# Local layers of a one-core model: scores in 64x32 array tiles, feed-forward by features, norms by log, exp and a Newton step

### What is the reference?

```python
def attn_layer(x, Wqkv, qs, ksc, Wo):
    q, k, v = jnp.split(x @ Wqkv, 3, -1)          # each cut into 16 heads of 64
    q = l2norm(q) * qs
    k = l2norm(k) * ksc
    q = q * cos * scale + rotate_half(q) * sin * scale
    k = k * cos * inv + rotate_half(k) * sin * inv
    out = local_attention(q, k, v)                # softmax(8 q k^T, masked) v, in windows
    return out @ Wo

def ffn_layer(x, g, bln, W1, b1, W2, b2):
    xn = (x - mu) / jnp.sqrt(var + 1e-05) * g + bln
    a, gate = jnp.split(xn @ W1 + b1, 2, -1)      # 341 features each
    return a * jax.nn.gelu(gate, approximate=False) @ W2 + b2

for i in range(6):
    x = attn_layer(shift_tokens(x), Wqkv[i], q_scale[i], k_scale[i], Wo[i]) + x
    x = ffn_layer(shift_tokens(x), ln_g[i], ln_b[i], W1[i], b1[i], W2[i], b2[i]) + x
```

### Which lines change?

Scores are made eight heads at a time in tiles of 64 rows and 32 columns, one head and one window of queries each, into both score banks; lowering, exponential and sums then work in these banks, and the probabilities go to SBUF when they are normalised. q is kept without zeros. The feed-forward keeps features on partitions, in chunks of 128, 128 and 85, with the bias as a per-partition operand of GELU and of the multiplication. The norms are clamped on GpSimd, pass through log and exp on ScalarE, and get a Newton step on GpSimd; ScalarE's order has two loads of a named function table per turn. The constants are loaded and built inside the block of the turns, after the first rows are asked for. Every engine's order is new.

```diff
+    TINY, LIFT = 1e-24, 512.0
...
-        qz = [sb(f"qz{i}", [P, PAIRS, SEQ // WIN, 2 * WIN]) for i in range(2)]
+        ln, nw = sb("ln", [P, TPS, 2 * H]), sb("nw", [P, 2 * H])
+        half = sb("half", [P, TPS])
+        qT = [sb(f"qT{i}", [P, PAIRS, SEQ]) for i in range(2)]
...
-        PTz = [sb(f"PTz{i}", [P, BLOCKS, 2, WIN]) for i in range(2)]
+        PTz = [sb(f"PTz{i}", [P, 4, 4, 2, WIN]) for i in range(2)]
...
-        F_BANK = (("normed", 3), ("gate0", 3), ("gate1", 3), ("lin0", 3), ("turn0", 3), ("lin1", 3), ("turn1", 3), ("out", 3))
+        F_BANK = (("normed", 3), ("gated0", 3), ("gated1", 3), ("gated2", 3), ("out", 3))
...
+                attention_rows(0, 0, True)
                 load_qkv(0, 0)
+                constants()
                 load_qkv(0, 1)
+                bias_rows()
                 load_later(0)
+                bias_terms()
...
-                    def scores(g):
...
+                    def scores(G):
+                        if not live:
+                            return
+                        if isinstance(n, int) and n == 0 and G == 0:
+                            pe.wait_ge(tables, TABLES)
+                            pe.wait_ge(zeroed, ZEROED)
+                        pe.wait_ge(qkT_ready, 8 * n + 7 + G)
+                        need(pe, norm_done, GROUPS * n + 2 * G)
+                        for c in range(4):
+                            for hf in range(2):
+                                r, own = D * hf, D * hf + WIN * min(c, 1)
+                                nc.tensor.matmul(ps_s[hf][WIN * c:WIN * c + WIN, :], identb[r:r + D, own:own + WIN],
+                                                 maskb[r:r + D, :, :].unsqueeze(1).to_broadcast([D, 4, 2, 2 * WIN]),
+                                                 start=True, stop=False, skip_group_check=True)
+                        for j in range(4):
+                            for e in range(2):
+                                for c in range(4):
+                                    w, c0 = 4 * (c // 2) + 2 * e + c % 2, (2 * j + e) * 2 * WIN
+                                    for hf in range(2):
+                                        r = D * hf
+                                        ins = nc.tensor.matmul(ps_s[hf][WIN * c:WIN * c + WIN, c0:c0 + 2 * WIN],
+                                                               qT[s][r:r + D, 4 * G + j, w * WIN:w * WIN + WIN],
+                                                               kT[s][r:r + D, 4 * G + j, w * WIN:w * WIN + 2 * WIN],
+                                                               start=False, stop=True, skip_group_check=True)
                         ins.then_inc(scored, 1)
...
-                    def hidden(t, k):
...
-                        if t == 0 and k == 0:
+                    def gated(k):
+                        if not live:
+                            return
+                        if k == 0:
                             pe.wait_ge(xnT_ready, n + 1)
                             pe.wait_ge(later_in, LATER * (layer + 1))
-                        f_free(("gate", "lin")[k] + str(t))
-                        c0 = FF * (1 - k)
...
-
-                    def turn_hidden(t):
...
+                        f_free(f"gated{k}")
+                        rows = FK[k]
+                        for x in range(2):
+                            c0 = FF * (1 - x) + k * P
+                            ins = nc.tensor.matmul(ps_f[0:rows, x * SEQ:x * SEQ + SEQ],
+                                                   W1[:, half_l, c0:c0 + rows].rearrange("p a n -> p (a n)"), xnT[:, :],
+                                                   start=True, stop=True)
+                        ins.then_inc(fw_made, 1)
 
                     def ff_out():
                         if not live:
                             return
-                        pe.wait_ge(hT_ready, 2 * n + 2)
+                        if isinstance(n, int) and n == 0:
+                            pe.wait_ge(biases, 16 * 2)
+                        pe.wait_ge(h_ready, 3 * n + 3)
...
-                            windows = slice(4 * t, 4 * t + 4)
-                            src = src.rearrange("p j (w q) -> p j w q", w=4)
-                            nc.scalar.copy(qz[s][0:D, pairs, windows, 0:WIN], src[0:D])
-                            ins = nc.scalar.copy(qz[s][D:P, pairs, windows, WIN:], src[D:P])
+                            ins = nc.scalar.copy(qT[s][:, pairs, t * P:t * P + P], src)
...
-                        nc.scalar.activation(E[g % 2][:, :], E[g % 2][:, :], ACT.Exp).then_inc(exp_done, 1)
+                        nc.scalar.activation(ps_s[g % 2][:, :], ps_s[g % 2][:, :], ACT.Exp).then_inc(exp_done, 1)
...
-                    def gelu(t):
...
+                    def gelu(k):
+                        if not live:
+                            return
+                        if isinstance(n, int) and n == 0 and k == 0:
+                            act.wait_ge(columns_in, 16 * 6)
+                        act.wait_ge(fw_made, 3 * n + k + 1)
+                        need(act, h_ready, 3 * (n - 1) + k + 1)
+                        rows, l = FK[k], bass.ds(n // SEQS, 1)
+                        nc.scalar.activation(gate[0:rows, k, :], ps_f[0:rows, 0:SEQ], ACT.Gelu, bias=b1[0:rows, 1, k, l]
+                                             ).then_inc(gelu_done, 1)
+
+                    def logs(t):
+                        if not live:
+                            return
+                        act.wait_ge(clamped, 2 * n + t + 1)
+                        nc.scalar.activation(ln[:, t, :], n2[:, t, :], ACT.Ln).then_inc(logged, 1)
+
+                    def roots(t):
+                        if not live:
+                            return
+                        act.wait_ge(logged, 2 * n + t + 1)
+                        need(act, scaled, 8 * (n - 1) + 4 * t + 4)
+                        nc.scalar.activation(rn[:, t, :], ln[:, t, :], ACT.Exp, scale=-0.5).then_inc(seeded, 1)
...
+                def tables_for_exp():
+                    act.preload_act_table_set("natural_log_exp_and_others")
...
-                        need(dve, pt_turned, GROUPS * n + g - 1)
-                        nc.vector.tensor_tensor(E[g % 2][:, :].rearrange("p (h k) -> p h k", h=8),
+                        nc.vector.tensor_tensor(ps_s[g % 2][:, :].rearrange("p (h k) -> p h k", h=8),
...
+                        need(dve, pt_turned, GROUPS * n + g - 1)
+                        nc.vector.tensor_tensor(E[g % 2][:, :].rearrange("p (h k) -> p h k", h=8),
+                                                ps_s[g % 2][:, :].rearrange("p (h k) -> p h k", h=8), den[g % 2][:, :].unsqueeze(2).to_broadcast([P, 8, 2 * WIN]),
...
-                    def multiply(t):
...
+                    def multiply(k):
+                        if not live:
+                            return
+                        if isinstance(n, int) and n == 0 and k == 0:
+                            dve.wait_ge(columns_in, 16 * 6)
+                        dve.wait_ge(gelu_done, 3 * n + k + 1)
+                        need(dve, w2_made, n)
+                        rows = FK[k]
+                        nc.vector.scalar_tensor_tensor(out=hT[0:rows, k, :], in0=ps_f[0:rows, SEQ:], scalar=b1[0:rows, 0, k, layer],
+                                                       in1=gate[0:rows, k, :], op0=ALU.add, op1=ALU.mult).then_inc(h_ready, 1)
...
-                    def norms(t, x):
...
+                    def clamp(t):
+                        if not live:
+                            return
+                        pool.wait_ge(n2_made, 8 * n + 4 * t + 4)
+                        nc.gpsimd.tensor_scalar(n2[:, t, :], n2[:, t, :], TINY, LIFT * LIFT, ALU.max, ALU.mult).then_inc(clamped, 1)
+
+                    def refine(t):
+                        if not live:
+                            return
+                        u = 2 * n + t
+                        pool.wait_ge(seeded, u + 1)
                         pool.sem_inc(pool_alone, 1)
-                        nc.gpsimd.tensor_scalar(n2[:, t, heads], n2[:, t, heads], 1e-24, None, ALU.max).then_inc(clamped, 1)
-                        pool.wait_ge(clamped, u + 1)
-                        nc.gpsimd.tensor_tensor(rn[:, t, heads], n2[:, t, heads], half[:, :], ALU.pow).then_inc(powed, 1)
+                        nc.gpsimd.tensor_tensor(nw[:, :], n2[:, t, :], rn[:, t, :], ALU.mult).then_inc(newton, 1)
+                        pool.wait_ge(newton, 3 * u + 1)
+                        nc.gpsimd.tensor_tensor(nw[:, :], nw[:, :], rn[:, t, :], ALU.mult).then_inc(newton, 1)
+                        pool.wait_ge(newton, 3 * u + 2)
+                        nc.gpsimd.tensor_scalar(nw[:, :], nw[:, :], -0.5, 1.5, ALU.mult, ALU.add).then_inc(newton, 1)
+                        pool.wait_ge(newton, 3 * u + 3)
+                        nc.gpsimd.tensor_tensor(rn[:, t, :], rn[:, t, :], nw[:, :], ALU.mult).then_inc(refined, 1)
```

(201 more changed lines are left out.)

189 lines of the change are left out of this document (51 added, 138 removed).

### What did one profiled run look like?

One profiled execution on the slowest core, in us unless ns is written; L12 is line 12 of the kernel. 1 busy time (PEld: TensorE's weight loads), 2 busy tenths in 40 slices (PEclk: granted clock), 3 DMA queues, 4 the chain that ended last, 5 costly groups with the idle time before them and its releaser, 6 DMA issues. The chain is left out here.

```text
span 4861.8 us, 122904 instructions
## 1 busy us (share of the span) xinstructions
PE 4430.7 (91%) x46344; PEld 3197.1 (66%) x46344; DVE 3621.5 (74%) x6997; ACT 3301.7 (68%) x6248; POOL 3572.1 (73%) x2862
## 2 busy tenths in 40 slices
PE   6888766799389999999999999999999999999996
PEld 4666454677157776777767776777767777677774
DVE  4999845566477877877777877777777778778774
ACT  5777522466167777777777777777777777777774
POOL 1777602211489898899889898898988998898982
PEclk8999978899699999999999999999999999999998
DMA  1000000332111111111111111111111111111111
GB/s 28 14 16 14 16 1 13 58 57 47 57 39 32 39 31 45 48 31 32 38 45 41 40 32 37 46 40 39 32 44 38 42 32 40 44 32 40 31 36 49
DMA packets 184909, 174.62 MB, mean 36 GB/s; under 512 B 127244, under 2 KB 167445, under 8 KB 173464
## 3 DMA queue, kind: packets, MB, share of 16 engines
q1 hardware_dynamic: 181272, 166.56, 14.4%
q10 hardware_dynamic: 3072, 0.40, 0.1%
HBM read 23.91 MB, written 4.22 MB: 6 GB/s over the span
## 5 line engine op out<-in xcount | busy, mean ns | idle before, releaser
L1738 PE MATMUL l_ps_w<-l_Wqkv,l_sT 128*128 128x512 f32 x2304 | 1203.5, 611 | 43.4 <-DVE l_t L2077 40.5
L2228 POOL TENSOR_TENSOR l_qk<-l_qk,l_t 128x512 f32<-128x512 f32 x768 | 973.1, 1272 | 345.3 <-DVE l_t L2077 345.3
L2239 POOL TENSOR_TENSOR l_rn<-l_n,l_half 128x16 f32<-128x16 f32 x384 | 1159.2, 3019 | 32.0
L2248 POOL TENSOR_TENSOR l_qk<-l_qk,l_rn 128x512 f32<-128x512 f32 x768 | 816.0, 1072 | 21.3
L1927 ACT ACTIVATE l_sq<-l_ps_w 128x512 f32<-128x512 f32 x768 | 460.7, 600 | 426.7 <-PE l_ps_w L1738 424.3
L2062 DVE TENSOR_REDUCE l_n<-l_sq 128x8 f32<-128x512 f32 x768 | 504.1, 677 | 22.3 <-ACT l_sq L1927 22.1
L2075 DVE TENSOR_TENSOR l_qk<-l_ps_w,l_ownq 128x512 f32<-128x512 f32 x384 | 263.4, 686 | 343.3 <-ACT l_sq L1927 342.9
L1748 PE MATMUL l_ps_t<-ident,l_qk 128*128 128x128 f32 x3072 | 478.1, 278 | 33.9 <-POOL l_qk L2248 16.3
L1738 PEld LDWEIGHTS l_ps_w<-l_Wqkv,l_sT 128*128 128x128 f32 x2304 | 379.3, 192 | 186.3 <-DVE l_t L2077 67.8
L1748 PEld LDWEIGHTS l_ps_t<-ident,l_qk 128*128 128x128 f32 x3072 | 345.0, 141 | 223.6 <-issue 118.4
L1764 PEld LDWEIGHTS l_ps_s<-l_kT,l_qz 128*64 128x64 f32 x12288 | 425.1, 139 | 29.8 <-issue 1.2
(11 more groups left out here) (289 smaller groups left out, 10091.4 us busy)
## 6 DMA issues: line engine op xcount, KB each, us to landing
l_Vs<-l_V SPq DMA_DIRECT2D x96, 768.0 KB, 5.3
l_Vs<-l_V SPq DMA_DIRECT2D x96, 128.0 KB, 5.3
l_Wqkv<-in_w_qkv_dram SPq DMA_DIRECT2D x12, 768.0 KB, 4.7
m_stack<-m_T SPq DMA_DIRECT2D x192, 32.0 KB, 1.9
a_qs<-a_qs SPq DMA_DIRECT2D x96, 64.0 KB
a_ks<-a_ks SPq DMA_DIRECT2D x32, 192.0 KB
l_xs<-X SPq DMA_DIRECT2D x96, 64.0 KB
l_xf<-X SPq DMA_DIRECT2D x96, 64.0 KB
```

The lines of the kernel that those rows point to most:

```text
L1738: nc.tensor.matmul(ps_w[j % 2][:, :], sT[:, t * P:t * P + P], Wqkv[:, c * CH:c * CH + CH], start=True, stop=True).then_inc(qkv_made, 1)
L2228: nc.gpsimd.tensor_tensor(qk[:, 4 * t + c, :], qk[:, 4 * t + c, :], t2[c % 2][:, :], ALU.add).then_inc(roped, 1)
L2239: nc.gpsimd.tensor_tensor(rn[:, t, heads], n2[:, t, heads], half[:, :], ALU.pow).then_inc(powed, 1)
L2248: nc.gpsimd.tensor_tensor(v, v, rn[:, t, HC * c:HC * c + HC].unsqueeze(2).to_broadcast([P, HC, D]), ALU.mult).then_inc(scaled, 1)
```

### What were the times without the change?

| | before |
|---|---|
| measured time, median of 3 | 4862.38 us |
| the profiled execution's own time | 4863.69 us |
| its span | 4861.8 us |
| TensorE busy (weight loads beside it) | 4430.7 us, 91% (3197.1 us, 66%) |
| VectorE / ScalarE / GpSimd busy | 3621.5 / 3301.7 / 3572.1 us |
| mean granted clock of TensorE | 0.962 |

### What happened to the run time?

Run time went down by 5.1%.

The changed kernel takes 4610.97 us (median of four runs, 4607.71 to 4611.92), against 4860.9 us beside it: a ratio of 0.9486, 95% interval 0.9471 to 0.9501, about 250 us less. The profiled execution's span is 4607.5 us (before 4861.8), the mean granted clock 0.962 in both.

The account below looks back on a forecast made before the run. The prediction took TensorE, fed in a fixed order, to set the step: about 3.0 us less in each of 96 steps (290 us) and about 20 us less setup take 4862 us to 4550, range 4380 to 4740.

Parts of the forecast that it names:

- a step 3.0 us shorter: Local layers, 96 sequence steps: the net of all per-step gains and losses, about 3.0 us a step, 290 us.
- a setup 20 us shorter: Setup block, behind a 68 us stretch in which TensorE idles: it is overlapped, about 20 us less.
- TensorE's list sets the step, and what counts is what it loses: Local layers: TensorE, busy 761.74 of 773 us and fed in fixed order, sets the step; its list's losses and waits count.
- Scores: Score matmuls on TensorE: from about 5.2 us a step to some 3.7, if eight array tiles run mostly together.
- Feed-forward: TensorE's list: bias matmuls and two hidden-row transposes go (1.6 us), columns about 0.3 us dearer; 1.3 us less.
- GpSimd's busy time: Norms on GpSimd: loses 4x3.02 us of `pow`, gains eight small operations, by estimate 9 us less a step.
- that relief: GpSimd's shorter work shortens the rotation's path and takes perhaps 0.3 us of waiting a step off TensorE.
- The slower case: New scores: each short record keeps 34 ns, 256 take 8.8 us, step 2.3 us longer, kernel near 5060 us; chance 0.09.

### Why the prediction came close, and where its steps failed

It said 4550 us (4380 to 4740) from a step 3.0 us shorter, 96 times, and a setup 20 us shorter; 4611 us was measured. A step is one item's passage, from one output projection to the next.

**The main cause.** TensorE's list per step became about 3.0 us shorter. Start to start, scores went from 5.0 to 3.24 us, the feed-forward from 3.8 (0.82 and three times 0.73 for hidden, 0.35 and 0.48 for the two turns of the hidden rows, now gone) to 2.6. In the kernel before, a score group began 1.26 us before the first of these records, a hidden matmul with its bias 0.73 us before the second and a turn 0.35 us before the third; the last two are the other turn and what follows it:

```profile
2309.09 1.12 PE L1738 MATMUL l_ps_w<-l_Wqkv,l_sT 128*128 128x512 f32 x2
...
2321.47 1.02 PE L1738 MATMUL l_ps_w<-l_Wqkv,l_sT 128*128 128x512 f32 x2
...
2326.66 3.74 PE L1807 MATMUL l_ps_o<-l_Wo,l_oT 128*128 128x128 f32 x32
...
2335.34 0.55 PE L1841 MATMUL l_ps_f<-ident,l_gate 128*128 128x128 f32 x3
2335.82 0.34 PE L1792 MATMUL l_ps_o<-l_PTz,l_Vs 128*64 128x64 f32 x4
```

The larger part, 1.75 us, is the scores', and it comes from eight array tiles running together. With the same matmuls ordered so that only two tiles alternate, a record takes 24 ns in place of 11, and the kernel 4828 us: 217 of the 250 us are gone (in that order the scores are 1.7 us a step dearer than in the kernel before). The shorter list could pay only because GpSimd's norms became shorter with it. With `pow` put back into the changed kernel it takes 4896 us, 285 more and slower than before, of which at most 75 are TensorE's lower granted clock (0.97 in place of 0.99). On the kernel before, leaving out half of the scores alone brought 33 us, leaving out the norms' root (a product in place of `pow`) 7, both 108. Each is needed, neither is enough, and their prices do not add up.

**"TensorE's list sets the step, and what counts is what it loses."** This premise failed as a rule for the kernel before. Taking 1.9 us off its list there, by leaving out half of the score matmuls, lowered the step by 0.22 us, because the scaled rows from GpSimd stood right behind (136.6 us of waits in place of 10.0). TensorE's 98% busy share hid a second limit 0.2 us below the first and a third 1.0 us below, at 34.73, which shows when the norms' root is left out as well. The sum held because the change moved these limits too. How much of the step from 34.73 to 32.73 belongs to the feed-forward's form and how much to the new orders was not tried apart.

**Terms.** Scores: from 5.2 to 3.7 us forecast, from 5.0 to 3.24 measured. The forecast 3.7 does not follow from its own premise: 256 records at half of 34 ns are 4.4 us before any mask, which would save at most 0.8 us and not 1.5. That it came near is luck: a record in eight tiles takes 11 ns, a third of the 32 before. Feed-forward: 1.3 us less forecast, about 1.2 measured. GpSimd's busy time: 9 us less forecast, 11 measured (from 685 to 485 us in 773, over 21.5 and 23 steps). What that relief is worth was put too low: 0.3 us of waiting a step, some 30 us, where `pow` put back costs 285. It is a condition of the whole gain and not a small term. The slower case, 34 ns a record whatever its tile, did not occur; its 2.3 us a step also left the masks out of the new scores while the old ones had them.

**Mean against floor.** The floor, the shortest step that repeats, is 32.73 us, 2.99 below 35.72, just as forecast. The mean is 33.44, and this 0.7 us over 88 ordinary steps, some 62 us, is what the prediction lacked. Its source is a stall that no row of the kernel before could show: TensorE stands idle in or right behind a run of short matmuls with no semaphore behind it. The changed kernel's timeline:

```profile
2378.78 0.50 PE L1720 MATMUL l_ps_s<-l_kT,l_qT 64*32 64x64 f32 x28
2380.98 0.27 PE L1720 MATMUL l_ps_s<-l_kT,l_qT 64*32 64x64 f32 x2 [1.69 <-issue]
```

There are 62 such stalls, 63 us in all. Ordinary steps with a stall take 33.81 us in the mean, the 32 without one 32.80. With half of the score matmuls left out there are none and the steps have no spread; with the feed-forward's row transfers left out the stalls and the spread stay. The cause is the supply of instructions. The instruction queue moves 6.05 MB before (and with half the matmuls), 7.62 MB after the change (queue, packets, MB, share of 16 engines). Before, then after:

```profile
q8 instruction: 369, 6.05, 0.5%
```

```profile
q8 instruction: 465, 7.62, 0.7%
```

These bytes alone do not make the stalls: with the scores in two tiles, at 24 ns a record, the same 7.62 MB pass with 11 stalls of 6.6 us. What differs is the pace at which the records use them up. The times of the packets, 16 KB each, show the link: in all 62 stalls TensorE starts again 1.2 to 1.6 us after a packet of this queue has ended, although only 6% of the time in the window lies so close behind a packet (the median distance is 4.0 us). The 11 stalls with two tiles, the 66 with rows straight from X and the 58 with `pow` put back all end within 1.2 to 1.6 us too.

**Setup and the rest of the sum.** 20 us forecast. The first matmul of the turns came 6.9 us after the block's start in place of 32.7, and the first output projection 34 us nearer to that start. The faster norms shorten the filling of the pipeline too: on the kernel before, leaving out the norms' root alone brought the first output projection 15 us nearer, half of the scores nothing. Against this the five crossings of a layer became only 0.6 us shorter and the last two steps 1.6, not 3.0. In the two profiled spans 211 us came from the steps in place of 290 and 34 from the setup and the filling in place of 20, with 9 more at the two ends of the launch. So the total is nearer than the steps because errors of opposite sign met in it, and that is luck too.

### What carries over to other kernels?

A busy share of 98% says which engine to shorten, not how far the step will follow. Cut the work in half by leaving it out, alone and together with the next engine's, before trusting a sum over one list. When small matmuls are packed into more array tiles, order them so that neighbours go through all the tiles in turn, look for idle time without a releaser in the denser instruction stream, and hold its ends against the packets of the instruction queue. In a steady loop compare the shortest step with the mean: the first shows the limits, the second what disturbs them.

### What did the runs show of the hardware?

Matmuls of 64 rows by 32 columns with 64 f32 columns of data, each with its own weight load, ran at 11 ns a record over eight tiles in turn and at 24 ns over two; the former shape of 128 by 64, over two tiles, took 32 ns. One round over all tiles (two records each) thus took 97 ns with two tiles and 174 ns with eight, 13 ns for each tile more. The Trainium skill, "TensorE: Matmul & The Clock Gate", "Measured speedup vs the span model", puts a pack's span at one matmul's duration plus about 4 ns for each further tile. The trace agrees in kind only: the 13 ns are three times that, though for two records and two weight loads a tile, so about 6 ns a record, and taken start to start; the measurement decides here.

A `pow` on GpSimd took 3.02 us for 128x16 and 5.45 us for 128x32, while products and scalings of 128x32 took 0.22 to 0.25 us and the clamp 0.32.

TensorE can outrun the supply of its instructions: 62 stalls of 63 us with records of 11 ns, 11 of 6.6 us with the same records at 24 ns, none with records of 32 ns or with runs of 11 ns half as long, and each ends 1.2 to 1.6 us after a 16 KB packet of the instruction queue.
